# Recommender tower on one core: an early one-hot field, a shared last eviction, moves on three queues, and four banks for the last layer 1

## The chip, the cores and the metric

The kernel runs on one core of one Trainium2 chip. The metric is device time in microseconds (us) of one execution. Engines are named as the profile names them: PE is the matmul engine (PEld its weight loads), DVE the vector engine, ACT the scalar engine, POOL the GpSimd engine, SP the queue that only issues transfers. DVE and ACT also copy results out of the matmul banks (PSUM); POOL and SP issue transfers (DMAs).

## The reference

For each of 2048 samples, 26 table rows of 128 floats are looked up and put behind a dense vector of 128 floats. All pairwise dot products of these 27 vectors are formed, and a three-layer network follows:

```
e = stack([tbl_f[ids[:, f]] for f in range(26)])       # 2048 x 26 x 128
T = concatenate([r_dense[:, None, :], e])              # 2048 x 27 x 128
z = upper_triangle(T @ T^T)                            # 2048 x 351
h = max(concatenate([z, r_dense]) @ W_top1 + b_top1, 0)   # 479 -> 512
h = max(h @ W_top2 + b_top2, 0)                           # 512 -> 256
y = h @ W_top3                                            # 256 -> 1
```

## The kernel before

The samples are cut into 8 blocks (NB) of 256, each of two halves of 128 (h = 0, 1). Block 7 is the last one.

**Lookups.** In each block the larger part of the 26 fields (17, and 19 in the last block) is gathered by POOL, one indirect transfer for each field and half (L317), 276 in all. PE transposes the gathered rows in groups of four fields (`transposes`, L339), and ACT and DVE in turn copy the groups into `fieldsT` (`fields_out`, L485 and L622). The other 9 fields (7 in the last block) have small tables and are looked up by matmul: DVE builds a one-hot matrix (L612), PE multiplies it with the high and the low part of the table, 16 matmuls a field (`onehots`, L352), and ACT evicts the result (`onehots_out`, L492).

**Gram products.** A block has 8 Gram tiles (NG) of 8 matmuls in the program, 16 in the trace (`grams`, L367); tiles 0 to 3 belong to half 0, tiles 4 to 7 to half 1. Two buffers alternate, so tile m waits until tile m - 2 is evicted (L361, L362). A tile holds four quadrants; ACT evicts three of them (L520), DVE one (L665). The tiles of half 0 and half 1 use the same memory `gram`, so in all but the last block the eviction of tile 4 waits until the transfers of half 0 have read it (L513, L658). In the last block half 1 goes to the memory of `rows`.

**Moves.** When the tiles of a half are evicted, nine transfers (MOVES, L226) bring the pairs i < j out of `gram` into `pairs`, where they lie as rows for layer 1. Move number k takes 26 - 3k rows of three pieces of 512 bytes, so that the sizes fall from 39.0 KB (number 0) by 4.5 KB a step to 7.5 KB (number 7), and 2.0 KB for number 8. SP issues all nine; in the last block SP issues the five with even numbers and POOL the four with odd ones (L229). Then ACT writes the high part of `pairs` (`pairs_high`, L506), DVE the low part (`pairs_low`, L643).

**Layers.** Layer 1 has four chunks (C1) of 128 outputs. Each is 12 matmuls into one bank: three for each of the three parts of `pairs`, and three for the dense part (L384 to L386). ACT applies bias and ReLU (L525). Layer 2 (`layer2`, L420) has two chunks, evicted by ACT (L534), weighted and summed by DVE (L649, L652); layer 3 is one matmul with ones (L428) and one ACT copy (L540), and SP stores 256 results (L273). One-hot fields and all layers share two banks `layer_ps`, taken in turn in the order of the list USES; each use waits until the bank's previous use is evicted.

**Order on PE** (L434 to L475). In block n: one-hot fields and transposes of half 0, layer 1 of block n - 1, transposes of half 1 between Gram tiles 0 to 3, layer 2 of block n - 1, tiles 4 and 5, then two transpose groups of block n + 1 and its first one-hot fields (EARLY_ONEHOTS, L77: two in block 1, one in blocks 2 to 7), and tiles 6 and 7. In block n + 1 the third and the fourth transpose group follow around the second one-hot field. Each engine carries out its own program in order. After the last block's tiles PE does layer 2 and 3 of block 6, then `last_layer1` (L398): the three dense matmuls of chunks 0 and 1 ahead of the wait for `pairs`, and 42 matmuls behind it (9 + 9 + 12 + 12), then layers 2 and 3 of block 7. ACT does, in this order: its part of the last eviction, `pairs_high` of half 0, the evictions of layers 2 and 3 of block 6, `pairs_high` of half 1, and the last layers (L589 to L596).

Of the kernel before, what the change touches and what calls it, by code (L numbers as in the profile page):

```python
# [13 lines left out]
P = 128  # L14

TRIO = 3
# [19 lines left out]
def dlrm_tower(nc, dense, ids, ids_t, gather_tables, onehot_tables, w1, b1, w2, b2, w3, out):  # L36
# [28 lines left out]
    STAGES = 4  # L65
    ACT_QUADS, DVE_QUADS = (1, 2, 3), (0,)

# [9 lines left out]
    EARLY_ONEHOTS = [0, 2] + [1] * (NB - 2)  # L77
# [17 lines left out]
    USES += [("layer1", NB - 1, c) for c in range(C1)]  # L95
# [3 lines left out]
    with ExitStack() as ctx:  # L99
# [36 lines left out]

        NU = NO + TRIO + 1
# [27 lines left out]
        pairs_moved = [sem(f"pairs_moved{h}") for h in range(TB)]  # L165
        pairs_moved_pool = [sem(f"pairs_moved_pool{h}") for h in range(TB)]
# [49 lines left out]

        def pairs_waits(eng, n, h):
            eng.wait_ge(gram_out_act, len(ACT_QUADS) * (NG * n + NH * (h + 1)))
            eng.wait_ge(gram_out_dve, len(DVE_QUADS) * (NG * n + NH * (h + 1)))
            if h == 0 and n > 0:  # L220
                eng.wait_ge(bank_made, layer1_done(n - 1))
# [7 lines left out]
        LAST_SP, LAST_POOL = MOVES[0::2], MOVES[1::2]  # L229
# [6 lines left out]
        def _(eng):  # L236
# [56 lines left out]
            for h in range(TB):  # L293
                move_pairs(eng, NB - 1, h, LAST_SP, pairs_moved[h])
# [4 lines left out]
        @block.gpsimd  # L299
        def _(eng):  # L300
            eng.memset(ident[:, :], 0.0).then_inc(ident_zeroed, 1)
            eng.iota(row_number_i[:, :], pattern=[[1, CHUNKS]], base=0, channel_multiplier=CHUNKS)\
               .then_inc(rows_numbered, 1)
            eng.wait_ge(ident_zeroed, 1)
            eng.affine_select(out=ident[:, :], in_=ident[:, :], compare_op=ALU.not_equal, fill=1.0,
                              base=0, pattern=[[-1, P]], channel_multiplier=1).then_inc(ident_ready, 1)

            for n in range(NB):
                for h in range(TB):
                    if n == 0 and h == 0:  # L310
                        eng.wait_ge(first_ids_loaded, 16)
                    elif n == 1 and h == 0:
                        eng.wait_ge(other_ids_loaded, 16)
                    for f in range(GATHERS[n]):
                        if n > 0 and f % FG == 0:
                            eng.wait_ge(turned, TURNS[n - 1][h] + f // FG + 1)
                        eng.indirect_dma_start(rows[:, h, f, :], None, gather_tables[f],  # L317
                                               bass.IndirectOffsetOnAxis(ap=gather_ids[:, n * TB + h, f:f + 1], axis=0))\
                           .then_inc(gathered[h][f], 16)
            for h in range(TB):  # L320
                move_pairs(eng, NB - 1, h, LAST_POOL, pairs_moved_pool[h])

        @block.tensor
        def _(eng):
# [33 lines left out]
            def grams(n, tiles):  # L358
                for m in tiles:
                    if n > 0 or m >= 2:  # L360
                        eng.wait_ge(gram_out_act, len(ACT_QUADS) * (NG * n + m - 1))  # L361
                        eng.wait_ge(gram_out_dve, len(DVE_QUADS) * (NG * n + m - 1))  # L362
# [15 lines left out]
            def layer1_products(n, c, tiles, first, last):  # L378
                ps = bank(("layer1", n, c))[:, 0:BS]
# [7 lines left out]
                if last:  # L387
                    mm.then_inc(bank_made, 1)
# [8 lines left out]

            def last_layer1():  # L398
# [35 lines left out]
            for n in range(NB):  # L434
# [35 lines left out]
                grams(n, range(EARLY_AT, NG))  # L470
            layer2(NB - 2)
            layer3(NB - 2)
# [5 lines left out]
        def _(eng):  # L478
# [17 lines left out]
            def pairs_high(n, h=None):  # L496
                if last_block(n):
                    eng.wait_ge(pairs_moved[h], 16 * (len(MOVES) * n + len(LAST_SP)))
                    eng.wait_ge(pairs_moved_pool[h], 16 * len(LAST_POOL))
# [10 lines left out]
            def gram_out(n, m):  # L510
# [7 lines left out]
                for q in ACT_QUADS:  # L518
                    to, of = quad_out(n, q, m)
                    eng.activation(to, of, ACT.Copy).then_inc(gram_out_act, 1)  # L520

# [27 lines left out]
            for n in range(NB):  # L549
# [43 lines left out]
            for c in range(C1):  # L593
                layer1_out(NB - 1, c)
# [4 lines left out]
        def _(eng):  # L599
# [55 lines left out]
            def gram_out(n, m):  # L655
# [7 lines left out]
                for q in DVE_QUADS:  # L663
# [124 lines left out]
```

## Time and profile before

| | us |
|---|---|
| median of 3 runs | 409.81 (408.19 to 412.49) |
| the profiled execution | 407.81 |
| its span, first to last instruction | 406.1 |
| PE busy | 368.8 (91% of the span) |
| POOL busy | 294.0 (72%) |
| DVE busy | 209.5 (52%) |
| ACT busy | 177.5 (44%) |
| mean granted PE clock | 0.97 of full speed |

Times in the rows are counted from the start of the span. The profiled execution takes 1.7 us more than its span, and is 2.0 us shorter than the median of the runs. A busy share says how long an engine had an instruction running; whether a saved instruction shortens the kernel is read from the waits and from the chain of work that ended last.

### The profile page before, as it was taken

To read this page: it belongs to the slowest core of one execution; us is meant where nothing else is said; L and a number is where in the kernel's file an instruction comes from. 1 tells how busy PE (TensorE), PEld (TensorE's weight loads), DVE (VectorE), ACT (ScalarE), POOL (GpSimd) and SP (SyncE) were. 2 spreads that over 40 slices of the span, in tenths; PEclk is the share of its full clock that TensorE was granted. 3 is DMA by queue.
4 is the path that set the end of the run, shared out by engine and by line. 5 is a ranking of instruction groups with operands and counts; after the bars stand their busy time and mean duration, and the time that the engine had idled before them with its cause. 6 is when DMAs were issued, how large, how long until landed. Compare 5 with 4: busy or idle time off the path is not lost.

```text
span 406.1 us, 7810 instructions
## 1 busy us (share of the span) xinstructions
PE 368.8 (91%) x2948; PEld 353.3 (87%) x2948; DVE 209.5 (52%) x490; ACT 177.5 (44%) x390; POOL 294.0 (72%) x291
## 2 busy tenths in 40 slices
PE   0868788999999999999999999999999999799966
PEld 0857687899999998999899999999899999799945
DVE  4998531875259352865259352856259342513210
ACT  3552333544264354445264444445264445245512
POOL 6787777778777777777777777777777777775420
PEclk9998859999999999999999999999999999899989
DMA  7885123251225223341325222341325122221110
GB/s 263 309 257 190 45 60 104 72 164 47 71 71 149 80 55 78 84 151 50 83 62 168 56 64 75 91 143 47 84 63 174 47 63 74 71 53 47 24 18 0
DMA packets 22847, 38.64 MB, mean 95 GB/s; under 512 B 7268, under 2 KB 14654, under 8 KB 22812
## 3 DMA queue, kind: packets, MB, share of 16 engines
q0 software_dynamic: 9536, 18.29, 17.3%
q1 hardware_dynamic: 13276, 19.86, 15.4%
q8 instruction: 24, 0.39, 0.4%
q14 instruction: 11, 0.09, 0.1%
HBM read 35.02 MB, written 0.01 MB: 86 GB/s over the span
## 4 chain that ended last, share of the span: by engine, by line
POOL 66%; issue 20%; PE 10%; DMA 2%; SPq 1%; ACT 0%; DVE 0%; POOLq 0%
POOL rows L317 66%; PE gram_ps L367 3%; PE layer L352 2%; PE layer L384 1%; PE layer L385 1%; PE layer L386 1%; SPq L226 1%; PE layer L420 1%; DMA rows<-in_table,gather_ids 1%; DMA pairs<-rows 1%; PE turned L339 1%; DMA gather_ids<-in_ids 0%; ACT rows L520 0%; DVE pairs L643 0%; PE layer L428 0%
## 5 line engine op out<-in xcount | busy, mean ns | idle before, releaser
L317 POOL DMA_INDIRECT rows<-in_table,gather_ids x276 | 286.2, 1037 | 85.2 <-issue 83.5
L352 PE MATMUL layer<-onehot,table_hi 128*128 128x256 f32 x560 | 139.1, 289 | 17.6 <-DVE table_lo L670 9.8
L352 PE MATMUL layer<-onehot,table_lo 128*128 128x256 f32 x560 | 136.5, 284 | 0.0
L612 DVE TENSOR_SCALAR onehot<-ids_all,row_number 128x512 fp32r<-128x512 int32 (+1 forms) x312 | 126.5, 467 | 19.1 <-PE layer L352 8.9
L367 PE MATMUL gram_ps<-fieldsT 128*122 128x104 f32 x1024 | 123.7, 277 | 5.9 <-ACT gram L520 4.6
L367 PEld LDWEIGHTS gram_ps<-fieldsT 128*122 128x122 f32 x1024 | 119.0, 194 | 11.0 <-ACT gram L520 6.0
L352 PEld LDWEIGHTS layer<-onehot,table_hi 128*128 128x128 f32 x560 | 108.0, 193 | 18.6 <-issue 17.8
L352 PEld LDWEIGHTS layer<-onehot,table_lo 128*128 128x128 f32 x560 | 108.2, 193 | 0.0
L520 ACT ACTIVATE gram<-gram_ps 26x208 f32<-26x208 f32 x180 | 60.5, 336 | 64.6 <-PE gram_ps L367 38.7
L492 ACT ACTIVATE fieldsT<-layer 128x256 f32<-128x256 f32 x70 | 44.7, 639 | 74.2 <-PE layer L352 73.8
L665 DVE COPY gram<-gram_ps 26x208 f32<-26x208 f32 x60 | 21.1, 361 | 80.5 <-PE gram_ps L367 47.4
L339 PE MATMUL turned<-ident,rows 128*128 128x128 f32 x276 | 46.5, 282 | 6.6 <-DMA rows<-in_table,gather_ids 6.2
L622 DVE COPY fieldsT<-turned 128x512 f32<-128x512 f32 (+2 forms) x40 | 26.2, 655 | 44.7 <-PE turned L339 43.3
L339 PEld LDWEIGHTS turned<-ident,rows 128*128 128x128 f32 x276 | 33.7, 146 | 10.4 <-DMA rows<-in_table,gather_ids 10.1
L384 PE MATMUL layer<-pairs_hi,w_hi 126*128 126x256 f32 (+1 forms) x96 | 27.9, 291 | 2.8 <-DVE pairs L643 2.8
L485 ACT ACTIVATE fieldsT<-turned 128x512 f32<-128x512 f32 (+2 forms) x40 | 27.8, 694 | 4.7 <-PE turned L339 4.1
L420 PE MATMUL layer<-h,w_sb 128*128 128x256 f32 x128 | 29.0, 380 | 0.0
L525 ACT ACTIVATE h<-layer,b_sb 128x256 f32<-128x256 f32 x32 | 15.1, 473 | 31.4 <-PE layer L386 30.5
L386 PE MATMUL layer<-pairs_hi,w_lo 126*128 126x256 f32 (+1 forms) x96 | 27.7, 289 | 0.0
L385 PE MATMUL layer<-pairs,w_hi 126*128 126x256 f32 (+1 forms) x96 | 27.6, 288 | 0.0
L420 PEld LDWEIGHTS layer<-h,w_sb 128*128 128x128 f32 x128 | 23.8, 191 | 2.8
L384 PEld LDWEIGHTS layer<-pairs_hi,w_hi 126*128 126x128 f32 (+1 forms) x96 | 18.8, 196 | 3.0 <-DVE pairs L643 3.0
(40 smaller groups left out, 173.7 us busy)
## 6 DMA issues: line engine op xcount, KB each, us to landing
ids_all<-in_ids_t SPq DMA_DIRECT2D x8, 640.0 KB
rows<-in_table,gather_ids POOLq DMA_INDIRECT x276, 2.6
ids_all<-in_ids_t SPq DMA_DIRECT2D x8, 512.0 KB, 3.9
gram<-in_tables SPq DMA_DIRECT2D x7, 512.0 KB, 5.6
h<-in_tables SPq DMA_DIRECT2D x2, 512.0 KB, 7.5
denseT<-in_dense SPq DMA_DIRECT2D x8, 128.0 KB, 2.4
h<-in_w SPq DMA_DIRECT2D x4, 256.0 KB, 3.4
pairs<-gram SPq DMA_DIRECT2D x15, 39.0 KB
```

Of the source, the lines that this page charges most:

```text
L317: eng.indirect_dma_start(rows[:, h, f, :], None, gather_tables[f], bass.IndirectOffsetOnAxis(ap=gather_ids[:, n * TB + h, f:f + 1], axis=0))\
L339: mm = eng.transpose(turned_ps[t % 2][:, at:at + P], rows[:, h, f, :], ident[:, :])
L352: mm = eng.matmul(bank(use)[:, 0:BS], part[:, f, half * HC + c, :], onehot[:, u % RING, f % UNIT, half * HC + c, :], start=(half == 0 and ...
L367: mm = eng.matmul(gram_ps[m % 2][0:GM, g, 0:QUADS * NI], left, right, start=True, stop=True)
L384: eng.matmul(ps, w_hi, hi, start=(first and k == tiles[0]), stop=False)
L385: eng.matmul(ps, w_hi, lo, start=False, stop=False)
L386: mm = eng.matmul(ps, w_lo, hi, start=False, stop=(last and k == tiles[-1]))
L420: mm = eng.matmul(bank(use)[:, 0:BS], w2_sb[:, k, c * P:(c + 1) * P], h1[:, k, :], start=(k == 0), stop=(k == C1 - 1))
L485: eng.activation(to, of, ACT.Copy).then_inc(turned_out[0], 1)
L492: eng.activation(fieldsT[:, :, :, NI - f].rearrange("p (h g) q -> p h q g", g=GR), layer_ps[k % 2][:, 0:BS].rearrange("p (h q g) -> p h q ...
L520: eng.activation(to, of, ACT.Copy).then_inc(gram_out_act, 1)
L612: eng.tensor_scalar(onehot[:, u % RING, 0:last + 1 - first, c, :], ids_all[:, first:last + 1, :], row_number[:, c:c + 1], None, ALU.is_equal)
```

## The change

Five things change.

1. EARLY_ONEHOTS is two instead of one for blocks 2 to 7: the second one-hot field of the next block is multiplied before Gram tiles 6 and 7 instead of behind the third transpose group.
2. The last block's tiles 4 to 7 are evicted by ACT in quadrants 2 and 3 and by DVE in quadrants 0 and 1, instead of three and one. `gram_waits` counts this.
3. The moves of the last block's half 1 are issued on three queues: numbers 0, 3 and 8 on SP, 4 to 7 on POOL, 1 and 2 on ACT. ACT issues its two right behind its last eviction, ahead of `pairs_high` of half 0. Half 0 is as before.
4. The last layer 1 has a bank of its own for each chunk: the two transpose banks and two halves of the first Gram buffer. All four chunks' dense matmuls run ahead of the wait for `pairs`: chunks 0 and 1 before layer 2 of block 6, chunks 2 and 3 between layers 2 and 3 of block 6. 36 matmuls are left behind the wait.
5. Layer 2 of the last block waits for each chunk of layer 1 by itself (`last_out`) in its first chunk, instead of for chunk 2 and then chunk 3.

```diff
+    LAST_ACT_QUADS, LAST_DVE_QUADS = (2, 3), (0, 1)
-    EARLY_ONEHOTS = [0, 2] + [1] * (NB - 2)
+    EARLY_ONEHOTS = [0] + [2] * (NB - 1)
...
+        last_ps = [turned_ps[0][:, 0:BS], turned_ps[1][:, 0:BS]]
+        last_ps += [gram_ps[0][:, g:g + BS // P, :].rearrange("p g c -> p (g c)") for g in (0, GT // 2)]
...
+        def gram_waits(eng, n, m):
+            last = max(0, m - NH) if last_block(n) else 0
+            eng.wait_ge(gram_out_act, len(ACT_QUADS) * (NG * n + m - last) + len(LAST_ACT_QUADS) * last)
+            eng.wait_ge(gram_out_dve, len(DVE_QUADS) * (NG * n + m - last) + len(LAST_DVE_QUADS) * last)
...
-        LAST_SP, LAST_POOL = MOVES[0::2], MOVES[1::2]
+        LAST_SP = (MOVES[0::2], [MOVES[0], MOVES[3], MOVES[8]])
+        LAST_POOL = (MOVES[1::2], MOVES[4:8])
+        LAST_ACT = ([], MOVES[1:3])
...
             def last_layer1():
-                n = NB - 1
-                eng.wait_ge(dense_split, n + 1)
-                for c in (0, 1):
-                    wait_bank(("layer1", n, c))
-                    layer1_products(n, c, [TRIO], True, False)
-                eng.wait_ge(pairs_lo_made, len(PARTS) * (n + 2))
+                eng.wait_ge(pairs_lo_made, len(PARTS) * (NB + 1))
                 for c in range(C1):
-                    if c >= 2:
-                        wait_bank(("layer1", n, c))
-                        layer1_products(n, c, range(TRIO + 1), True, True)
-                    else:
-                        layer1_products(n, c, range(TRIO), False, True)
+                    layer1_products(NB - 1, c, range(TRIO), False, True)
...
             def layer2(n):
-                eng.wait_ge(bank_out, NUMBER["layer1", n, C1 - 2] + 1)
+                if not last_block(n):
+                    eng.wait_ge(bank_out, NUMBER["layer1", n, C1 - 2] + 1)
...
-                        if c == 0 and k == C1 - 1:
+                        if c == 0 and last_block(n):
+                            eng.wait_ge(last_out, k + 1)
+                        elif c == 0 and k == C1 - 1:
...
+            eng.wait_ge(dense_split, NB)
+            last_layer1_dense(range(2))
             layer2(NB - 2)
+            gram_waits(eng, NB - 1, NG - 1)
+            last_layer1_dense(range(2, C1))
             layer3(NB - 2)
             last_layer1()
...
+            move_pairs(eng, NB - 1, 1, LAST_ACT[1], pairs_moved_act)
             pairs_high(NB - 1, 0)
```

## Rows read from the trace of the kernel before

**Rows 1.** Waits of PE, whole run: waiting line, releaser, total us, times, longest

```profile
PE turned L339 <- DMA rows<-in_table,gather_ids: 6.2, 6, 1.9
PE gram_ps L367 <- ACT gram L520: 4.6, 7, 1.0
```

**Rows 2.** Chain that ended last, around 350: start us, us, what

```profile
347.71 3.45 DMA rows<-in_table,gather_ids
...
351.64 8.98 PE layer L352 x64
...
375.87 7.06 PE gram_ps L367 x64
```

**Rows 3.** Timeline from block 6 to 7: start, us, engine, line, tile, [idle before <- releaser]

```profile
338.85 2.14 ACT L520 ACTIVATE gram<-gram_ps 26x208 f32<-26x208 f32 x6 [3.83 <-DMA pairs<-gram]
339.96 2.27 PE L367 MATMUL gram_ps<-fieldsT 128*122 128x104 f32 x19 [0.66 <-ACT gram L520]
349.86 0.33 PE L339 MATMUL turned<-ident,rows 128*128 128x128 f32 x1 [1.20 <-DMA rows<-in_table,gather_ids]
351.21 0.43 PE L339 MATMUL turned<-ident,rows 128*128 128x128 f32 x1 [1.02 <-DMA rows<-in_table,gather_ids]
```

**Rows 4.** Timeline from block 0 to 1, where two one-hot fields are early already

```profile
74.60 0.38 PE L352 MATMUL layer<-onehot,table_hi 128*128 128x256 f32 x1 [0.63 <-ACT fieldsT L492]
```

**Rows 5.** Timeline of the last eviction and what ACT and DVE do next

```profile
382.95 1.06 ACT L520 ACTIVATE rows<-gram_ps 26x208 f32<-26x208 f32 x3 [0.65 <-PE gram_ps L367]
382.95 0.36 DVE L665 COPY rows<-gram_ps 26x208 f32<-26x208 f32 x1 [1.35 <-PE gram_ps L367]
383.91 0.60 ACT L506 ACTIVATE pairs_hi<-pairs 126x256 fp32r<-126x256 f32 x2
386.42 0.47 ACT L534 ACTIVATE h<-layer,b_sb 128x256 f32<-128x256 f32 x1 [1.19 <-PE layer L420]
388.19 0.37 ACT L540 ACTIVATE h<-layer 1x256 f32<-1x256 f32 x1 [1.29 <-PE layer L428]
390.91 0.61 ACT L506 ACTIVATE pairs_hi<-pairs 126x256 fp32r<-126x256 f32 x2 [2.35 <-DMA pairs<-rows]
```

**Rows 6.** Chain that ended last: SP's issues of the last half

```profile
384.03 0.88 SPq L226
...
384.96 0.81 SPq L226
...
386.68 1.52 SPq L226
...
388.25 2.64 DMA pairs<-rows
```

**Rows 7.** Timeline: POOL's issues of the last half, and SP's nine of block 6

```profile
384.62 3.40 POOL L226 DMA_DIRECT2D pairs<-rows  x4 [4.51 <-ACT rows L520]
...
329.95 7.33 SPq L226 DMA_DIRECT2D pairs<-gram  x9
```

**Rows 8.** Line 226 on POOL, last half: issue in ns, min/median/max

```profile
L226 POOL DMA_DIRECT2D pairs<-rows x4: 565/809/1246, 384.6 to 387.5; - x4
```

**Rows 9.** DMA issues of the last half: KB, us from issue to landing

```profile
pairs<-rows POOLq DMA_DIRECT2D x1, 34.5 KB, 3.9
...
pairs<-rows POOLq DMA_DIRECT2D x1, 16.5 KB, 2.6
pairs<-rows POOLq DMA_DIRECT2D x1, 7.5 KB, 3.3
```

**Rows 10.** Timeline of PE in the tail

```profile
387.56 0.59 PE L428 MATMUL layer<-h,ones 128*1 128x256 f32 x2 [1.18 <-DVE h L652]
392.04 0.41 PE L384 MATMUL layer<-pairs_hi,w_hi 126*128 126x256 f32 x1 [2.80 <-DVE pairs L643]
```

**Rows 11.** Chain that ended last: products of the last layer 1, then layer 2

```profile
392.45 0.21 PE layer L385
...
396.08 0.12 PE layer L385
...
398.82 3.47 PE layer L420 x16
```

**Rows 12.** Stretches: us, busy (x) PE PEld DVE ACT POOL, granted clock, DMA share, GB/s

```profile
351.20:353.00 1.80, 1.79 (x9) 1.79 (x10) 0.00 (x0) 0.50 (x1) 1.22 (x2) 0.53 0.24 58
386.00:388.00 2.00, 0.82 (x4) 0.11 (x2) 1.02 (x3) 0.47 (x1) 2.00 (x3) 1.00 0.27 36
393.00:394.00 1.00, 1.00 (x7) 1.00 (x7) 0.00 (x0) 0.00 (x0) 0.00 (x0) 0.50 0.07 16
396.00:397.00 1.00, 1.00 (x11) 1.00 (x10) 0.00 (x0) 0.47 (x1) 0.00 (x0) 1.00 0.00 0
```

More of the change, by code:

```diff
@@ L94, in dlrm_tower @@
             USES += [("layer2", n - 1, c) for c in range(C2)] + [("layer3", n - 1, 0)]
-    USES += [("layer1", NB - 1, c) for c in range(C1)]
     USES += [("layer2", NB - 1, c) for c in range(C2)] + [("layer3", NB - 1, 0)]
@@ L165, in dlrm_tower @@
         pairs_moved = [sem(f"pairs_moved{h}") for h in range(TB)]
+        pairs_moved_act = sem("pairs_moved_act")
+        last_made = sem("last_made")
+        last_out = sem("last_out")
         pairs_moved_pool = [sem(f"pairs_moved_pool{h}") for h in range(TB)]
@@ L215, in layer1_done, with in_last @@
             return NUMBER["layer1", n, C1 - 1] + 1
+        def in_last(n, m):
+            return last_block(n) and m >= NH
+        def gram_waits(eng, n, m):
+            last = max(0, m - NH) if last_block(n) else 0
+            eng.wait_ge(gram_out_act, len(ACT_QUADS) * (NG * n + m - last) + len(LAST_ACT_QUADS) * last)
+            eng.wait_ge(gram_out_dve, len(DVE_QUADS) * (NG * n + m - last) + len(LAST_DVE_QUADS) * last)
         def pairs_waits(eng, n, h):
-            eng.wait_ge(gram_out_act, len(ACT_QUADS) * (NG * n + NH * (h + 1)))
-            eng.wait_ge(gram_out_dve, len(DVE_QUADS) * (NG * n + NH * (h + 1)))
+            gram_waits(eng, n, NH * (h + 1))
             if h == 0 and n > 0:
@@ L227, in move_pairs @@
                               gram_of(n, h)[i:NI, i:i + k, :]).then_inc(moved, 16)
-        LAST_SP, LAST_POOL = MOVES[0::2], MOVES[1::2]
+        LAST_SP = (MOVES[0::2], [MOVES[0], MOVES[3], MOVES[8]])
+        LAST_POOL = (MOVES[1::2], MOVES[4:8])
+        LAST_ACT = ([], MOVES[1:3])
+        assert all(len(LAST_SP[h]) + len(LAST_POOL[h]) + len(LAST_ACT[h]) == len(MOVES) for h in range(TB))
         PARTS = [(K1[0], slice(0, TRIO - 1)), (K1[TRIO - 1], slice(TRIO - 1, TRIO))]
@@ L378, in layer1_products @@
             def layer1_products(n, c, tiles, first, last):
-                ps = bank(("layer1", n, c))[:, 0:BS]
+                ps = last_ps[c] if last_block(n) else bank(("layer1", n, c))[:, 0:BS]
                 for k in tiles:
@@ L396, in layer1, with last_layer1_dense @@
                     layer1_products(n, c, range(TRIO + 1), True, True)
+            def last_layer1_dense(chunks):
+                for c in chunks:
+                    layer1_products(NB - 1, c, [TRIO], True, False)
             def last_layer1():
-                n = NB - 1
-                eng.wait_ge(dense_split, n + 1)
-                for c in (0, 1):
-                    wait_bank(("layer1", n, c))
-                    layer1_products(n, c, [TRIO], True, False)
-                eng.wait_ge(pairs_lo_made, len(PARTS) * (n + 2))
-                for c in range(C1):
-                    if c >= 2:
-                        wait_bank(("layer1", n, c))
-                        layer1_products(n, c, range(TRIO + 1), True, True)
-                    else:
-                        layer1_products(n, c, range(TRIO), False, True)
+                eng.wait_ge(pairs_lo_made, len(PARTS) * (NB + 1))
+                for c in range(C1):
+                    layer1_products(NB - 1, c, range(TRIO), False, True)
             def layer2(n):
-                eng.wait_ge(bank_out, NUMBER["layer1", n, C1 - 2] + 1)
+                if not last_block(n):
+                    eng.wait_ge(bank_out, NUMBER["layer1", n, C1 - 2] + 1)
                 for c in range(C2):
@@ L497, in pairs_high @@
                 if last_block(n):
[L498 to L499 removed]
+                    eng.wait_ge(pairs_moved[h], 16 * (len(MOVES) * n + len(LAST_SP[h])))
+                    eng.wait_ge(pairs_moved_pool[h], 16 * len(LAST_POOL[h]))
+                    if LAST_ACT[h]:
+                        eng.wait_ge(pairs_moved_act, 16 * len(LAST_ACT[h]))
                 else:
@@ L517, in gram_out, with last_layer1_out @@
                     eng.wait_ge(lo_made, NO)
-                for q in ACT_QUADS:
+                for q in LAST_ACT_QUADS if in_last(n, m) else ACT_QUADS:
                     to, of = quad_out(n, q, m)
                     eng.activation(to, of, ACT.Copy).then_inc(gram_out_act, 1)
+            def last_layer1_out(c):
+                eng.wait_ge(last_made, c + 1)
+                eng.activation(h1[:, c, :], last_ps[c], ACT.Relu, bias=b1_sb[:, c:c + 1]).then_inc(last_out, 1)
             def layer1_out(n, c):
@@ L593, in _ @@
             for c in range(C1):
[L594 removed]
+                last_layer1_out(c)
             layer2_out(NB - 1)
@@ L662, in gram_out @@
                     eng.wait_ge(lo_made, NO)
-                for q in DVE_QUADS:
+                for q in LAST_DVE_QUADS if in_last(n, m) else DVE_QUADS:
                     to, of = quad_out(n, q, m)
```

10 lines of the change are left out of this document (5 added, 5 removed).

## The prediction

> **What bounds the kernel now.** I read the waits of PE first. PE waits for gathered rows 6.2 us in all and for Gram evictions 4.6 us [rows 1], so PE is nearly always fed, and the question is which of these waits end on the chain that sets the end. The chain around 350 answers it: it runs through POOL's gathers up to one that lands at 351.2, and from there through PE alone: four one-hot fields, layer 1 of block 6, the transposes and Gram tiles, to 382.9 [rows 2]. So there are two stretches. Before 351.2 POOL's gathers decide, and PE waits twice for them at the end, 1.20 and 1.02 us [rows 3]: PE may come up to 2.2 us later, or any amount earlier, and the end stays. Behind 382.9 nothing overlaps any more: eviction, issue and landing of the moves, `pairs_high`, `pairs_low`, layer 1, 2, 3, store. This tail is where the change can pay.
>
> In the tail the timeline shows the steps. The eviction ends at 384.01 (382.95 + 1.06) on ACT, while DVE is done after 0.36 [rows 5]. SP starts at 384.03, and its fifth move starts at 388.25 and lands 2.64 us later, at 390.89 [rows 6]. POOL starts 0.6 us after the eviction, at 384.62, and ends at 388.02 [rows 7]; its last move (0.57 us to issue, so from 387.45) lands 3.3 us after its start, at 390.75 [rows 8, 9]. Both queues thus end within 0.15 us of each other. Relieving SP alone would gain 0.15 us; what counts is the later of all queues. PE starts at 392.04, runs 42 products until 398.82, and layer 2 takes 3.47 [rows 10, 11].
>
> **Early one-hot field.** Gram tile 6 waits 0.66 us because ACT evicts tile 4 only from 338.85 on, when the moves of half 0 have landed [rows 3]. One more one-hot field ahead (about 2 us: the one there starts at 337.2, and its end and the 0.66 of wait reach 339.96) covers this. But the field also leaves the place where it covered ACT: ACT has to evict tile 7 and the first one-hot field before PE may use that bank for the third field. The entry to block 1 has two early fields already, and there PE waits 0.63 us for just this [rows 4]. So each of the six later entries loses 0.66 and gains 0.63: nothing. Bounds: 0.66 gained or 0.63 lost an entry, 4.0 us earlier or 3.8 later over six; the first ends in a longer wait for the gathers, the second would eat the 2.2 us of slack and add 1.6. I take 0.
>
> **Shared eviction.** Two quadrants each: ACT 2/3 of 1.06 = 0.71, DVE 2 x 0.36 = 0.72 [rows 5]. The last tile is out at 383.67 instead of 384.01: 0.34 us earlier, all on the path. Tiles 4 to 6 gain nothing, since PE runs through them without a wait (7.06 us for four tiles [rows 2]).
>
> **Moves on three queues.** POOL keeps four moves, so it is late next. It starts at 383.67 + 0.61 = 384.28. Its moves are smaller (21.0 to 7.5 KB for 34.5 to 7.5). Two of the four issues of before took about 0.57, all four 3.40 [rows 7, 8]; bounds for the new four are 4 x 0.57 = 2.3 and 3.4. I take 2.6, as only the first and largest may be longer. The last one starts at 386.3 and lands 3.3 us later, as the same move did before [rows 9]: 389.6. Bounds: 388.6 (2.3, and 2.6 us to land as for 16.5 KB) and 390.4 (3.4 and 3.3).
> SP issues three (0.88, 0.8, then number 8): number 8 starts near 385.5 and lands by 388.1 with the 2.64 of before. ACT has never issued a move in this trace. Bounds are POOL's 0.57 and SP's slowest, 1.52 [rows 6, 8]; I take SP's usual 0.81 (nine of them take 7.33 [rows 7]), 1.7 us for both, until 385.4. Number 1 on POOL took 3.9 from issue to landing [rows 9], so both land before 389.
> What queues behind ACT's two issues: `pairs_high` of half 0 (0.60, until 386.0), then layer 2's evictions of block 6. The first of them comes some 0.5 us late, which only PE's second chunk hides, the second is not late. ACT must then evict layer 3 of block 6 before it may touch half 1. That ended at 388.56 [rows 5] and moves back by the six dense products now ahead of layer 2: 6 x 0.12 = 0.72, to 389.28. This is a floor for `pairs_high` of half 1. With 1.52 an issue it would be 1.2 us later, 390.5. The landing at 389.6 is just above the floor, so `pairs_high` starts at 389.6 instead of 390.91: **1.3 us gained** (bounds 1.6 by the floor, 0.4 with ACT late). From there to PE it is 1.13 us as before (390.91 to 392.04): PE starts at 390.75.
>
> The Trainium skill, "Perfetto Trace Analysis", section "DMA Instruction — HWDGE (DVE, Sync)", speaks against a second hardware queue: the descriptor generator is one block, locked by one sequencer while it generates. By that, SP's and ACT's five issues would follow one another as SP's five did, which is the second rival below; the trace has only one such queue at work and cannot tell.
>
> **Four banks.** Behind the wait stand 36 products instead of 42. The six moved ones cost 0.12 each at full clock, where they move to: chunks 0 and 1 delay layer 2 of block 6 (counted above), chunks 2 and 3 fit into the 1.18 us in which PE waits for DVE ahead of layer 3 [rows 10]. Six fewer at the end, which ran at 0.12 [rows 11]: **0.7 us gained**. The separate waits of layer 2 gain nothing: chunk 2's eviction was done when PE came to it, as the chain goes from layer 1 straight into layer 2.
>
> **The clock.** The products run at 0.21 each until about 395.8 and at 0.12 from there: the granted clock is 0.50 in 393 to 394 and 1.00 in 396 to 397 [rows 11, 12], that is 1.2 and 2.4 GHz. PE had been idle for 2.80 us ahead [rows 10]. The same came after the two waits of 1.20 and 1.02 before 351.2 (0.53 granted behind them), but not after the 1.18 us at 387 alone [rows 12]. Half clock costs 17 products x 0.09 = 1.6 us. In the changed kernel PE is idle from about 388.8 (layer 3 of block 6) to 390.75, 1.95 us, with some 0.4 before layer 3. That sum, 2.35, is nearest to the 2.2 that was followed by half clock, so I take half clock, with little certainty.
>
> **Sum.** 1.3 + 0.7 = 2.0 us less. The profiled execution goes from 407.8 to 405.8; against the median, 2.0 us above the profiled one before, that is 409.8 - 2.0 = **407.8 us**.
>
> **Rivals.**
> - *Full clock in the last layer 1*: idle 1.95 instead of 2.80 us. 36 products at 0.12 and 0.2 for the first are 4.5 instead of 6.8: 2.3 instead of 0.7 gained, 409.8 - 3.6 = 406.2. For it: 1.18 us did no harm. Against it: 2.2 in two pieces did.
> - *Hardware issues follow one another*, and one is held up as SP's fourth was (1.52 for a move of 12 KB [rows 6]). Then the fifth lands as before, less the 0.34 of the eviction: 409.8 - 0.3 - 0.7 = 408.8.
> - *Slower: the issues hold each other up.* SP's 1.52 came while POOL was issuing too. If three queues make each of the five hardware issues that long, one behind the other, the last starts at 383.7 + 4 x 1.57 = 390.0 and lands at 392.6, 1.7 us later than now; less 0.7 for the products: 410.8. It decides from a landing at 391.6 on. Against it: only one of SP's five was that long.
> - *The early field costs without paying*: the 0.63 at six entries, with the 0.66 still there. 3.8 less 2.2 of slack is 1.6 us late: 409.8 - 2.0 + 1.6 = 409.4. Against it: the field's 2 us is three times the wait that it is to cover.
> - *The half clock behind 351.2 goes too*, because PE's idle time there is split otherwise. It costs 1.6 us like the other: 404.6 with a full clock in the last layer 1, 406.2 without.
>
> **Numbers.** Chances: forecast 0.36, full clock 0.27, issues one behind the other 0.13, issues holding each other up 0.06, early field costs 0.10, half clock behind 351.2 gone 0.08. The range takes in all cases at their points, 404.4 to 410.8, with the scatter of the runs outside. About 1% (4.1 us) is what a measurement of this kernel can tell from no change. Faster than 405.7 is the last rival with full clock (0.05), and what the scatter of the three runs brings there from full clock (0.09) and the forecast (0.04): 0.18. Slower than 413.9 is reached only by scatter from 410.8 and 409.4: 0.05. Within 1%: 0.77.
>
> **What would show it.** PE's wait of 0.66 ahead of Gram tile 6 gone and about 0.6 ahead of the third one-hot field new, in every block; still a wait for gathers just before 351, on a landing at 351.2; the last eviction 0.7 long; POOL's fourth move landing last, near 389.6; `pairs_high` of half 1 starting then; 36 products, in about 6.1 us. Wrong would be: a landing on SP or ACT as the last, ACT still busy with layer 2 or 3 of block 6 when the moves have landed, products at 0.12 from the first, or PE no longer waiting for gathers in block 7.

## The result, and the profile after

The changed kernel takes 413.45 us (median of 19 runs, 411.48 to 416.25), the kernel before 409.57 (19 runs): ratio 1.0089, 95% interval 1.0070 to 1.0107. It is 3.9 us slower, where 2.0 us less was forecast, and above the forecast's range (404.4 to 410.8). The profiled execution took 411.85 us with a span of 409.6, against 407.81 and 406.1: 4.0 us more, 3.5 of them between the spans.

The chain of the changed kernel that ended last, at the place of [rows 2]:

```profile
351.17 2.04 POOL rows L338
...
353.52 1.16 POOL rows L338
...
354.99 3.41 DMA rows<-in_table,gather_ids
...
358.45 0.33 PE turned L360
```

The gather that PE waits for lands at 358.4 instead of 351.2. From PE's start behind it to the end of the span it is 51.2 us, where it was 54.9. So the tail won 3.7 us and the gathers lost 7.2; the difference is the 3.5 us between the spans. The waits of PE, as in [rows 1]:

```profile
PE turned L360 <- DMA rows<-in_table,gather_ids: 14.1, 15, 2.5
...
PE layer L373 <- ACT fieldsT L514: 2.6, 3, 1.2
...
PE gram_ps L387 <- ACT gram L544: 1.3, 1, 1.3
```

The Gram waits are gone but for one near 69.5, at the end of block 0, as forecast. Of the six waits for the third one-hot field that were forecast only one came, 0.84 us in block 6: at the other entries PE waits for gathered rows instead. That is the first row, and it was not forecast: PE now waits for gathers in blocks 2 to 5 as well as in block 7. The groups of gathers, before and after (busy us, mean ns | idle):

```profile
L317 POOL DMA_INDIRECT rows<-in_table,gather_ids x276 | 286.2, 1037 | 85.2 <-issue 83.5
```

```profile
L338 POOL DMA_INDIRECT rows<-in_table,gather_ids x276 | 293.2, 1062 | 85.3 <-issue 82.3
```

The same 276 gathers take 7.0 us more, with the same idle time. Most take 0.94. Past the first block, six of the kernel before take 1.9 us or more, about one every 45 us, which is a block's time; of the changed kernel eleven do: a second one stands at the entry of five of the blocks 2 to 7. (At the sixth, block 3, a gather began 0.44 us before DVE's first instruction there and took 0.94; it depends on when a gather begins.) The timelines of DVE and POOL at one such entry of the changed kernel:

```profile
118.50 0.36 DVE L694 COPY gram<-gram_ps 26x208 f32<-26x208 f32 x1 [1.34 <-PE gram_ps L387]
118.79 0.43 DVE L657 COPY fieldsT<-denseT 128x256 f32<-128x256 f32 x1
119.04 1.63 DVE L641 TENSOR_SCALAR onehot<-ids_all,row_number 128x512 fp32r<-128x512 int32 x4
...
118.46 2.33 POOL L338 DMA_INDIRECT rows<-in_table,gather_ids  x1 [0.30 <-issue]
```

and at an entry of the kernel before:

```profile
253.17 0.44 DVE L628 COPY fieldsT<-denseT 128x256 f32<-128x256 f32 x1
254.34 1.85 DVE L612 TENSOR_SCALAR onehot<-ids_all,row_number 128x512 fp32r<-128x512 int32 x4 [0.72 <-PE layer L352]
...
252.96 0.94 POOL L317 DMA_INDIRECT rows<-in_table,gather_ids  x1 [0.30 <-issue]
254.21 0.94 POOL L317 DMA_INDIRECT rows<-in_table,gather_ids  x1 [0.30 <-issue]
```

In the kernel before, DVE's builds wait 0.72 us for PE to finish the first half of the block's second one-hot field, whose buffer they reuse. With that field early, the buffer is free at the entry: Gram copy, dense copy and four builds follow each other without a gap from 118.50 to 120.67, and the gather that began at 118.46 ends at 120.79, 0.12 behind the run. The kernel before has such a run too, at another place of each block, and its one long gather stands there:

```profile
231.69 0.36 DVE L665 COPY gram<-gram_ps 26x208 f32<-26x208 f32 x1 [0.96 <-PE gram_ps L367]
231.98 1.65 DVE L612 TENSOR_SCALAR onehot<-ids_all,row_number 128x512 fp32r<-128x512 int32 x4
...
231.74 2.02 POOL L317 DMA_INDIRECT rows<-in_table,gather_ids  x1 [0.30 <-issue]
```

The run ends at 233.63, the gather at 233.76, again some 0.12 later. Seven of the changed kernel's eleven long gathers end so, and five of the six before. The other four, and the other one before, end 0.82 us behind the run, as the one in block 6:

```profile
306.00 1.63 DVE L641 TENSOR_SCALAR onehot<-ids_all,row_number 128x512 fp32r<-128x512 int32 x4
307.81 1.68 DVE L641 TENSOR_SCALAR onehot<-ids_all,row_number 128x512 fp32r<-128x512 int32 x4 [0.19 <-issue]
...
305.91 2.54 POOL L338 DMA_INDIRECT rows<-in_table,gather_ids  x1 [0.30 <-PE turned L360]
```

The program ends every group of four builds with a drain (L643): DVE's next instruction then starts only when the earlier ones are done, here with a gap of 0.19 us. Without a drain they overlap (the first build starts at 119.04, the dense copy ends at 119.22). The gather ends at 308.45, inside the next group: once the gap had come, this gather went on beside it.

The Trainium skill, "SBUF — State Buffer", sections "SBUF: two separate sides" and "A bandwidth-pool intuition that's wrong (but worth ruling out)", describes this: GpSimd cannot write the descriptors of a transfer while DVE holds the port pair that both share, and goes on about 115 ns behind DVE's end. The traces agree with 0.12 us in twelve of the seventeen long gathers; that the hold lasts over five or six short DVE instructions is what these traces show. Which port mode DVE's instructions use no trace here shows.

The tail's timelines, at the place of [rows 5 to 7, 9]: eviction, issues and what follows on ACT:

```profile
390.19 0.70 ACT L544 ACTIVATE rows<-gram_ps 26x208 f32<-26x208 f32 x2 [1.01 <-PE gram_ps L387]
390.19 0.76 DVE L694 COPY rows<-gram_ps 26x208 f32<-26x208 f32 x2 [0.95 <-PE gram_ps L387]
391.03 2.33 SPq L243 DMA_DIRECT2D pairs<-rows  x3
391.04 2.15 ACTq L243 DMA_DIRECT2D pairs<-rows  x2
391.57 2.26 POOL L243 DMA_DIRECT2D pairs<-rows  x4 [4.21 <-DVE rows L694]
...
396.19 0.37 ACT L568 ACTIVATE h<-layer 1x256 f32<-1x256 f32 x1 [1.33 <-PE layer L446]
...
396.75 0.61 ACT L530 ACTIVATE pairs_hi<-pairs 126x256 fp32r<-126x256 f32 x2 [0.19 <-DMA pairs<-rows]
```

The DMA issues of POOL (KB, us from issue to landing):

```profile
pairs<-rows POOLq DMA_DIRECT2D x1, 21.0 KB, 2.2
...
pairs<-rows POOLq DMA_DIRECT2D x1, 7.5 KB, 2.5
```

The chain from the last move on, at the place of [rows 6, 11]:

```profile
392.67 4.06 DMA pairs<-rows
...
398.27 0.12 PE turned L405
...
402.44 3.47 PE layer L438 x16
```

PE's timeline at the first product, and the stretch of the products with the granted clock, as [rows 10, 12]:

```profile
397.88 0.39 PE L404 MATMUL turned<-pairs_hi,w_hi 126*128 126x256 f32 x1 [1.73 <-DVE pairs L672]
```

```profile
398.00:402.00 4.00, 4.00 (x34) 4.00 (x35) 0.00 (x0) 1.42 (x3) 0.00 (x0) 1.00 0.01 4
```

The last move lands at 396.73, 5.8 us behind the eviction (6.9 before), and the 36 products take 4.56 us at a granted clock of 1.00 (6.78 before).

### The profile page after: what moved, and what is told of

It reads as the page before. It is cut to its first block, busy times and chain, and to the rows that moved or that the text cites. A ratio compares the mean times of both kernels' runs of the same rounds, so it can differ in the third digit from the quotient of the medians.

```text
span 409.6 us, 7812 instructions
## 1 busy us (share of the span) xinstructions
PE 369.6 (90%) x2948; PEld 353.5 (86%) x2948; DVE 209.4 (51%) x494; ACT 175.4 (43%) x386; POOL 299.7 (73%) x291
## 4 chain that ended last, share of the span: by engine, by line
POOL 58%; PE 21%; issue 17%; DMA 3%; DVE 0%; SPq 0%; ACT 0%; POOLq 0%
POOL rows L338 58%; PE gram_ps L387 7%; PE layer L373 7%; DMA rows<-in_table,gather_ids 2%; PE layer L438 2%; PE turned L360 2%; DMA pairs<-rows 1%; PE layer L404 1%; PE layer L406 1%; PE layer L405 1%; DMA gather_ids<-in_ids 0%; SPq L243 0%; PE layer L446 0%; PE turned L404 0%; DVE rows L694 0%
## 5 line engine op out<-in xcount | busy, mean ns | idle before, releaser
L338 POOL DMA_INDIRECT rows<-in_table,gather_ids x276 | 293.2, 1062 | 85.3 <-issue 82.3
L373 PE MATMUL layer<-onehot,table_hi 128*128 128x256 f32 x560 | 140.7, 291 | 16.8 <-DVE table_lo L699 9.8
L373 PE MATMUL layer<-onehot,table_lo 128*128 128x256 f32 x560 | 138.3, 287 | 0.0
L373 PEld LDWEIGHTS layer<-onehot,table_hi 128*128 128x128 f32 x560 | 109.7, 196 | 18.3 <-issue 14.7
L373 PEld LDWEIGHTS layer<-onehot,table_lo 128*128 128x128 f32 x560 | 109.8, 196 | 0.0
L553 ACT ACTIVATE h<-layer,b_sb 128x256 f32<-128x256 f32 x28 | 13.3, 474 | 25.5 <-PE layer L406 25.5
L404 PE MATMUL layer<-pairs_hi,w_hi 126*128 126x256 f32 (+1 forms) x84 | 23.7, 282 | 0.0
L406 PE MATMUL layer<-pairs_hi,w_lo 126*128 126x256 f32 (+1 forms) x84 | 23.7, 282 | 0.0
L405 PE MATMUL layer<-pairs,w_hi 126*128 126x256 f32 (+1 forms) x84 | 23.5, 280 | 0.0
L405 PEld LDWEIGHTS layer<-pairs,w_hi 126*128 126x128 f32 (+1 forms) x84 | 15.9, 190 | 0.0
```

The costliest lines, as they stand in the source:

```text
L373: mm = eng.matmul(bank(use)[:, 0:BS], part[:, f, half * HC + c, :], onehot[:, u % RING, f % UNIT, half * HC + c, :], start=(half == 0 and ...
L404: eng.matmul(ps, w_hi, hi, start=(first and k == tiles[0]), stop=False)
L405: eng.matmul(ps, w_hi, lo, start=False, stop=False)
L406: mm = eng.matmul(ps, w_lo, hi, start=False, stop=(last and k == tiles[-1]))
```

## The experiments

The theory, called P in the expectations: DVE's unbroken run at the entry of a block (instructions that follow each other without a gap) holds a gather of POOL, and the early field makes that run. Rivals put the loss into the tail, into the transfers around the gathers, or into PE's new order itself. "Long" counts the gathers of 1.9 us or more past the first block; the sum is that of all 276. Both are of the one profiled execution of a run, whose time can be up to 3.5 us off the median. Each ratio is to runs of the kernel before on the same chip at the same time; e8, e9, e11, e12, e14 and e15 rest on four executions each, e2 on five, the others on seven to ten.

| run | median us | ratio to before (95%) | gathers' sum | long |
|---|---|---|---|---|
| before | 409.57 | 1 | 286.2 | 6 |
| changed | 413.45 | 1.0089 (1.0070 to 1.0107) | 293.2 | 11 |
| e1_one_early | 407.07 | 0.9946 (0.9921 to 0.9971) | 287.2 | 6 |
| e2_field_only | 416.62 | 1.0145 (1.0103 to 1.0187) | 296.5 | 13 |
| e3_gap_on_dve | 407.74 | 0.9935 (0.9906 to 0.9965) | 288.1 | 6 |
| e4_drains | 406.00 | 0.9904 (0.9864 to 0.9945) | 270.8 | 0 |
| e5_drains_one_early | 405.29 | 0.9928 (0.9886 to 0.9971) | 268.6 | 0 |
| e6_before_drains | 408.74 | 0.9975 (0.9938 to 1.0011) | 269.1 | 0 |
| e7_two_queues | 409.55 | 1.0008 (0.9975 to 1.0041) | 288.7 | 6 |
| e8_one_drain | 402.65 | 0.9852 (0.9782 to 0.9922) | 283.2 | 0 |
| e9_one_drain_one_early | 399.27 | 0.9740 (0.9685 to 0.9796) | 280.7 | 0 |
| e10_run_without_field | 407.65 | 0.9968 (0.9935 to 1.0002) | 288.9 | 6 |
| e11_before_one_drain | 402.69 | 0.9843 (0.9786 to 0.9899) | 280.2 | 0 |
| e12_one_drain_again | 402.46 | 0.9836 (0.9779 to 0.9892) | 282.8 | 0 |
| e13_full_run_no_field | 411.83 | 1.0060 (1.0027 to 1.0093) | 295.1 | 13 |
| e14_drain_at_entry | 404.85 | 0.9882 (0.9841 to 0.9924) | 285.5 | 4 |
| e15_best_again | 399.54 | 0.9746 (0.9705 to 0.9788) | 281.2 | 0 |

### The parts apart: e1 and e2

e1 is the changed kernel, e2 the kernel before, each with the other's line:

```diff
-    EARLY_ONEHOTS = [0] + [2] * (NB - 1)
+    EARLY_ONEHOTS = [0, 2] + [1] * (NB - 2)
```

> The changed kernel with one early one-hot field again in blocks 2 to 7 (the early-field part undone, all else kept). Theory P (the early field lengthens POOL's gathers, because DVE's one-hot builds then follow its copies without a gap and POOL's descriptor writing is held meanwhile): only one gather a block over 1.9 us, the last gather of block 7's first half issued near 347.7 as before and not at 355.0, PE past its last gather wait near 351.2; the tail keeps its 3.8 us (51.1 us from there to the end instead of 54.9), so about 3 to 4 us faster than before, ratio 0.990 to 0.993. Rival T (the late moves, evictions or banks of the tail are the loss, the gathers differ by chance): still slower than before, ratio near 1.009.

> The kernel before with nothing changed but two early one-hot fields in blocks 2 to 7. Theory P: two gathers a block over 1.9 us, POOL's gathers end about 7 us later than before, and the whole kernel is about 5 to 7 us slower, ratio 1.012 to 1.018. Rival T: the field alone is neutral, ratio 0.998 to 1.002.

Both moved as P says: without the field 2.5 us faster than before (3 to 4 expected), with the field alone 7.0 us slower and its gathers 10.3 us longer in sum. The tail is not the loss.

### Gaps on DVE: e3, e4, e8

e3 adds one wait ahead of the builds at the entry, e4 a drain between any two builds of a half, e8 only one in the middle:

```diff
                     dense_field(n)
+                    if n > 1:                                        # e3
+                        eng.wait_ge(bank_out, NUMBER["onehot", n, 0] + 1)
...
                 for c in range(half * HC, (half + 1) * HC):
+                    if c > half * HC:                                # e4
+                    if c == half * HC + HC // 2:                     # e8, in its place
+                        eng.drain()
                     eng.tensor_scalar(...)
```

> The changed kernel with one added wait on DVE: in blocks 2 to 7 its one-hot builds at the entry of a block wait until ACT has evicted the block's first one-hot field, some 1.8 us behind the last Gram tile. PE's early field stays. Theory P: DVE's unbroken run (Gram copy, dense copy, four builds) is cut, the second long gather of each block is gone, the last gather of block 7's first half is issued at 347.5 to 349, and the kernel is 3 to 4 us faster than before, ratio 0.989 to 0.994. Rival D (the gathers are slowed by the transfers around them, the nine moves that SP issues at the entry of a block, or by PE's new order itself): long gathers and time stay, ratio near 1.009.

> The changed kernel with a drain of DVE's pipeline between any two builds of a one-hot half (three more drains a half), so that DVE leaves a short gap behind every build. Order and waits are as in the changed kernel. Theory P: POOL gets its turn in the gaps, the gathers over 1.9 us vanish, at the block's entry and at the other place where the kernel before has one a block too; the gathers are done well before 347 and PE becomes the only bound in blocks 2 to 6; faster than before by 4 to 8 us, ratio 0.980 to 0.990, unless the added DVE time (some 0.1 us a drain, 0.3 a half) makes PE wait for one-hots. Rival D: gathers as long as without the drains, ratio 1.009 or more.

> The changed kernel with a single drain in the middle of each one-hot half, so that two builds follow each other and then DVE leaves a gap. Theory P (a gather is held until the unbroken run of DVE ends): runs are about half as long, so the long gathers shrink from 2.0 to 2.6 us to 1.3 to 1.7 but do not vanish; gathers sum to 275 to 285 us (293 without drains, 271 with three), the kernel is at 405 to 408. Rival G (any single gap anywhere in the burst is enough, or the hold is not by length): no gather over 1.2 us, sum near 271, or nothing changed, near 293.

PE's early field stands in all three, and in all three the second long gather is gone. e3 came out at 0.9935, inside its range, e4 at 0.9904, just short of the 0.980 to 0.990 expected. Timelines of e3 at an entry:

```profile
256.31 1.76 DVE L641 TENSOR_SCALAR onehot<-ids_all,row_number 128x512 fp32r<-128x512 int32 x4 [1.00 <-ACT fieldsT L514]
...
254.83 0.96 POOL L338 DMA_INDIRECT rows<-in_table,gather_ids  x1 [0.30 <-issue]
256.09 0.94 POOL L338 DMA_INDIRECT rows<-in_table,gather_ids  x1 [0.31 <-issue]
```

The transfers around the gathers are the same as in the changed kernel, so they are not the cause. e4 takes the other long gather away too: 270.8 us in sum. Where gathers no longer stand in its way, it shows the field's price on PE:

```profile
PE layer L373 <- ACT fieldsT L514: 7.5, 8, 1.1
```

Six of these eight waits stand at the entries of blocks 2 to 7, 0.91 us each. In e8 the held gathers take 1.5 to 1.7 us and sum to 283.2, as expected; at 402.65 the kernel is 2.4 us faster than the expected 405 to 408. Why it also beats e4, which has shorter gathers, e5 below shows in part.

### Field and drains together: e5, e6, e9, e11, e12, e15

e5 and e6 are the changed kernel with one early field and the kernel before, with e4's drains; e9 and e11 the same with e8's single drain; e12 and e15 repeat e8 and e9.

> The changed kernel with the drains between the one-hot builds and with one early field again in blocks 2 to 7. In the kernel with drains and two early fields PE waits 7.5 us (8 times) for ACT at the third field, and POOL no longer sets the pace. Theory N (on PE alone the early field is neutral, as forecast: 0.63 against 0.66 an entry): those waits go and some 4.8 us of waits for Gram evictions return; within 1 us of the kernel with drains and two fields, 405 to 407. Rival C (on PE alone the early field costs, since ACT's wait is near 0.95 an entry and the Gram wait 0.66): 2 to 3 us faster than that kernel, 403 to 404.

> The kernel before with nothing but the drains between the one-hot builds. Theory P: the one long gather a block goes too, gathers sum to about 270 us instead of 286 and end 15 us earlier, but PE is the bound in blocks 2 to 6 and only the 2.2 us of waits before 351 and the half clock behind them can be gained: 1 to 4 us faster than before, ratio 0.990 to 0.998. Against the run with drains, one early field and the changed tail it should be slower by the tail's 3 to 4 us. Rival (drains themselves cost PE, through one-hots that come later): ratio 1.000 or more, with PE waiting for DVE.

> The changed kernel with the single drain in each one-hot half and one early field again. With the drain the early field should no longer cost POOL anything. Theory P: it costs and gives little either way, 401.5 to 404 beside 402.65 of the same kernel with two fields, gathers sum to 277 to 284. Rival E (the early field still lengthens gathers in spite of the drain, since half runs at the entry still hold them): 2 to 4 us faster than with two fields, 399 to 401.

> The kernel before with nothing but the single drain in each half. Theory P: the one long gather a block shrinks from 2.0 to near 1.5, gathers sum to 278 to 284, PE's waits before 351 shrink: 2 to 4 us faster than before, ratio 0.990 to 0.995. Together with the tail's 2.5 to 3.8 this gives the 402.65 of the run with the drain and the changed tail. Rival (the drain helps only beside the early field): 0.999 to 1.001.

> The changed kernel with the single drain, the fastest so far, once more for a narrower figure: 402 to 404, ratio 0.983 to 0.988. Theory P and its rival G do not differ here; it tells whether the 402.65 of four runs holds, and whether one drain beats three (406.0).

> The changed kernel with the single drain in each half and one early field, the fastest so far (399.27), once more for a narrower figure: 398.5 to 400.5, ratio 0.970 to 0.978. If it comes out near 402.5, the early field costs nothing once DVE leaves a gap, and the first figure was chance.

With three drains the field makes no difference that can be told (0.9904 and 0.9928 with overlapping intervals), which is theory N. But three drains cost PE: in e5 it waits for DVE's builds,

```profile
PE layer L373 <- DVEq L645: 3.8, 7, 0.7
```

and e6, with gathers 17 us shorter, gains nothing that can be told. One drain is better than three: e11 is 6.7 us faster than the kernel before in its comparison, where 2 to 4 were expected. The gather that PE waited for at 351 is issued 6.5 us earlier (341.3 instead of 347.7), and PE no longer waits for it. And PE was not the bound in blocks 2 to 6 as assumed: from the dense copy of block 2 to that of block 7 it is 223.9 us instead of 226.8. Of these 2.9 us, 1.4 are at the transposes of gathered rows (PE spends 27.3 us on them before, 25.9 in e11), and 1.1 are shorter Gram waits (3.3 before, 2.2). With one drain the field still costs 3 us (402.5 against 399.4, twice each), so the rival E comes nearest. The gathers are only 2.1 us longer in sum (282.8 in e12, 280.7 in e9). PE's wait at the third field is 1.0 us in e9 and in e12

```profile
PE layer L373 <- ACT fieldsT L514: 4.2, 7, 0.9
```

while e9 has 3.8 us of Gram waits and e12 0.7. The two profiled executions differ by 0.6 us only, because the last layer 1 ran at full clock in e12 and at half clock in e9, 1.5 us longer. What the 3 us of the medians are made of stays open.

### The run without the field: e10 and e13

e10 adds two, e13 four DVE copies ahead of the dense copy in the kernel e1:

```diff
+                if n > 1:
+                    for k in range(4):                               # e10: range(2)
+                        eng.tensor_copy(spare[k][:, :]..., denseT[:, :]...).then_inc(spare_made, 1)
                 eng.tensor_copy(fieldsT[:, :, :, 0]..., denseT[:, :]...).then_inc(dense_in_fields, 1)
```

> The changed kernel with one early field, as in the first run of this list, and with two added DVE copies (dense vector to spare memory, some 0.25 to 0.43 us each, nothing reads them) ahead of the dense copy at the entry of blocks 2 to 7. They fill the 0.7 us gap that DVE has there and nothing else changes; PE's order has one early field. Theory P: an unbroken run of DVE stands at the entry again, the second gather over 1.9 us a block returns in most blocks (three or more of six), and the kernel loses 3 to 7 us of that run: 410 to 414. If the gap is only partly filled, gathers over 1.9 us return in some blocks only. Rival F (it takes PE's early field or its traffic, not DVE's run): no added long gather, 406.5 to 408.

> As the run with two added DVE copies and one early field, but with four of them. In that run a gap of 0.26 us was left between the dense copy (end 255.80) and the first build (256.06), and its gather took 1.37 us; a third copy of 0.22 closes the gap, a fourth makes sure. Theory P: Gram copy, four copies, dense copy and four builds follow each other without a gap, some 3.2 us, and a gather of 1.9 us or more stands at the entry of most of blocks 2 to 7 with PE's early field absent; the kernel loses 4 to 8 us of the 407.07 with one early field: 411 to 415, ratio 1.004 to 1.014. Rival F (it takes PE's early field or its traffic): no long gather there, 407 to 408.5.

e10 missed: it lost nothing (407.65 beside 407.07). Its timelines show why:

```profile
255.35 0.45 DVE L666 COPY fieldsT<-denseT 128x256 f32<-128x256 f32 x1
256.06 1.67 DVE L643 TENSOR_SCALAR onehot<-ids_all,row_number 128x512 fp32r<-128x512 int32 x4 [0.26 <-PE layer L375]
...
254.56 1.37 POOL L340 DMA_INDIRECT rows<-in_table,gather_ids  x1 [0.30 <-issue]
```

The copies end at 255.80, the gather at 255.93, in the gap of 0.26 that was left. e13 closes the gap:

```profile
258.86 0.36 DVE L705 COPY gram<-gram_ps 26x208 f32<-26x208 f32 x1 [1.34 <-PE gram_ps L389]
259.15 1.08 DVE L663 COPY spare<-denseT 128x256 f32<-128x256 f32 x4
260.07 0.46 DVE L666 COPY fieldsT<-denseT 128x256 f32<-128x256 f32 x1
260.33 1.64 DVE L643 TENSOR_SCALAR onehot<-ids_all,row_number 128x512 fp32r<-128x512 int32 x4
...
258.95 1.96 POOL L340 DMA_INDIRECT rows<-in_table,gather_ids  x1 [0.30 <-issue]
```

A long gather stands at all six entries, and the kernel loses 4.8 us against e1 with PE's order unchanged. PE does not wait for DVE in these blocks; its waits for gathers in e1 and in e13 are

```profile
PE turned L360 <- DMA rows<-in_table,gather_ids: 8.2, 8, 2.1
...
PE turned L362 <- DMA rows<-in_table,gather_ids: 15.4, 15, 2.1
```

So DVE's run does it by itself. It also shows a limit: this gather ends at 260.91, inside the run of ten instructions and 1.06 us before its end. It is the same at all six entries, and each time the gather ends 0.12 to 0.13 us behind the first of the four builds. Why POOL gets its turn there, and in the shorter runs only at their end, stays open.

### One cut: e14

The changed kernel with `eng.drain()` between the dense copy and the first build at the entry of blocks 2 to 7.

> The changed kernel, two early fields, with one added drain on DVE a block: between the dense copy and the first build at the entry of blocks 2 to 7; none inside the builds. Theory P: the run of Gram copy, dense copy and four builds is cut into two, the held gather ends at the cut or is held by the 1.6 us of builds alone; the second gather over 1.9 us goes or shrinks below 1.6, the one at the other place stays at 2.0; 407 to 410, ratio 0.995 to 1.001. Rival L (the four builds alone are enough to hold a gather for 2 us): second long gather stays, 412 to 414.

```profile
254.31 0.42 DVE L657 COPY fieldsT<-denseT 128x256 f32<-128x256 f32 x1
254.90 1.68 DVE L641 TENSOR_SCALAR onehot<-ids_all,row_number 128x512 fp32r<-128x512 int32 x4 [0.17 <-issue]
...
254.00 0.94 POOL L338 DMA_INDIRECT rows<-in_table,gather_ids  x1 [0.30 <-issue]
255.24 1.06 POOL L338 DMA_INDIRECT rows<-in_table,gather_ids  x1 [0.30 <-issue]
```

A gap of 0.17 us is enough at all six entries: the gather there takes 0.94 or 0.95. The next one begins inside the four builds and takes 0.97 to 1.15, so that the rival L is out. Four gathers of 2.0 us or more are left at the other place of a block, where no drain was added. The kernel is faster than expected, 8.6 us less than the changed one, with six drains.

### The third queue: e7

e1 with the lists of moves as before:

```diff
-        LAST_SP = (MOVES[0::2], [MOVES[0], MOVES[3], MOVES[8]])
-        LAST_POOL = (MOVES[1::2], MOVES[4:8])
-        LAST_ACT = ([], MOVES[1:3])
+        LAST_SP = (MOVES[0::2], MOVES[0::2])
+        LAST_POOL = (MOVES[1::2], MOVES[1::2])
+        LAST_ACT = ([], [])
```

> The changed kernel with one early field and with the last half's moves as before: the five even ones on SP, the four odd ones on POOL, none on ACT; shared eviction and four banks stay. It prices the third queue. From the end of the last eviction to the last landing the kernel before took 6.9 us, the changed one 5.8. Theory Q (the third queue gains 1.1 us of landing, the banks the rest): landing 6.9 us behind the eviction, PE idle for 2.3 to 2.5 us ahead of the last layer 1 and more often at half clock in it, 1 to 2.5 us slower than the run with one early field and three queues, ratio to before 0.995 to 1.000. Rival S (the queues do not matter since ACT's eviction of layer 3 of block 6 or the shared transfer engines set the end): the same as that run, 0.9946.

It is 0.6% slower than e1 (1.0008 against 0.9946, each to the runs of before on its own chip), 2.5 us. In its profile the chain ends on POOL's last move,

```profile
390.04 3.06 DMA pairs<-rows
```

at 393.1, 6.9 us behind the eviction (386.20) as in the kernel before. That is 1.1 us of landing. The products of the last layer 1 begin at half clock and take 1.5 us more than e1's. Part of the 2.5 us may be chance: this profile's gathers were 2 us later than e1's already. The five issues that SP makes alone, in the kernel before and in e7, are

```profile
384.03 4.91 SPq L226 DMA_DIRECT2D pairs<-rows  x5
...
386.27 4.12 SPq L243 DMA_DIRECT2D pairs<-rows  x5
```

## Why the prediction was wrong

- **The step that failed is the early one-hot field, "I take 0".** The sum stopped at PE, and took the gathers as fixed ("PE may come up to 2.2 us later, or any amount earlier, and the end stays"). What DVE does once the field is early was not followed: its builds wait for the second field's buffer, and that wait was the gap in which POOL worked. The term is 7.2 us between the profiles, 6.4 between the changed kernel and e1, 7.0 in e2, where the bounds were 4.0 earlier and 3.8 later. The rival "costs without paying" named the field as well, but put its price on PE. The kernel before could have shown it: a gather of 2.02 beside DVE's run at 231.7, one a block, and a mean of 1037 ns where an undisturbed gather takes 0.94 us.
- **The field on PE.** This half of the step was near: the Gram wait of 0.66 us went, as forecast. The wait for the third field was put at 0.63 an entry; e4, where gathers do not hide it, has 0.91, and e8 and e12 have 0.50 to 0.85.
- **Shared eviction.** 0.34 us forecast; the last tile was out 0.80 us behind PE's end at 390.17, where it took 1.09 from 382.92: 0.29.
- **Moves on three queues.** Landing 5.9 us behind the eviction forecast, 5.8 measured, but not by the queue named. POOL's four issues took 2.26 us (2.6 taken) and landed after 2.2 to 2.5 instead of 3.3, so that POOL's last move was in 1.0 us before the end of the moves; the last one was SP's, 4.06 us after its start instead of at most 2.64. The prediction had named a last landing on SP as a sign of being wrong. The floor was right: ACT's eviction of layer 3 of block 6 ended at 396.56, 5.61 us behind the eviction (5.61 forecast), and `pairs_high` followed the landing at 396.73. That the landing came out right is luck: two errors cancelled.
- **Hardware issues one behind the other**, the second rival: SP's three and ACT's two stand side by side, 391.03 to 393.36 and 391.04 to 393.19, 4.5 us of issue in 2.3, where five issues on SP alone took 4.91 and 4.12. So this rival did not come, nor the slower one in which the issues hold each other up. The prediction took from the Trainium skill, "Perfetto Trace Analysis", section "DMA Instruction — HWDGE (DVE, Sync)", where the descriptor generator is locked for exclusive use, that the issues of SP and ACT follow one another. The trace does not show this; whether they exclude each other for a part of each issue it does not tell.
- **Four banks.** 42 to 36 products as forecast; they took 4.56 us, which is the full-clock rival's 4.5, and the tail as a whole won 3.7 us, where that rival has 3.6 and the forecast 2.0. PE had been idle for 1.73 us. The choice of half clock missed in this execution, and it could not be made from the idle time: of the twelve profiles with three queues, with 1.6 to 1.8 us idle ahead of the products, six have the products at full clock (the changed kernel, e1, e8, e10, e12, e13) and six at half clock for most of them (e3, e4, e5, e9, e14, e15), 1.3 to 1.5 us longer. In the five with 2.7 to 2.9 us idle (before, e2, e6, e7, e11) the products run or begin at half clock.
- **Slack of PE.** "Up to 2.2 us" held only at the last wait. e11 shows that blocks 2 to 6 follow POOL's pace in part too, through small waits between the transposes.

## What to carry to other kernels

An engine's wait can be another engine's working time: before a wait of DVE is removed, look at what GpSimd is doing there, and count the longest of its gathers, not only their mean. Where GpSimd issues transfers beside DVE copies and one-hot builds, a gap on DVE (one drain in the middle of each group of four builds) is worth trying: with the changed tail, one early field and one drain the kernel takes 399.3 us, 2.6% less than before, and 399.5 in a second set of runs. More drains are not better: three in each group made PE wait for the builds.

## What the runs showed of the hardware

A gather of 0.94 us can take 1.9 to 2.7 when it meets an unbroken run of DVE instructions of some 2 us. It ends 0.12 to 0.13 us behind the run in twelve of the seventeen cases of the two kernels (as at 118.46 and 231.74), and 0.82 us behind it in the other five. Gaps of 0.17 and 0.26 us on DVE let it through. In a run of 3.1 us it ended 1.06 us before the run's end, six times of six. Issue from SP and from ACT overlaps: 4.5 us of it in 2.3 us. SP's last landing came 4.06 us after the start of its last move, of 2.0 KB, where it had been 2.64, with ACT's two larger moves on their way; which of SP's last two moves that landing belongs to the trace does not tell. Half clock followed 1.8 us of idle time in some executions and not in others.
